# Sparse FFN blocks of 256 rows in plain float32, with the first layer's weights copied per block and the second FFN in one region

### What does this kernel compute?

```python
x = x + 0.5 * _L0_ffn_ref(_layernorm(x), ...)      # mixture of 8 experts, two chosen per token
x = x + _L0_attn_ref(_layernorm(x), ...)           # attention, 16 heads of 4, on the left half of x
x = x + 0.5 * _L0_ffn_ref(_layernorm(x), ...)      # the same mixture again

def _L0_ffn_ref(x, ...):                           # E = 8 experts, D = 128, H = 256
    logits = xt @ gate_w.T + gate_b
    top_v, top_i = jax.lax.top_k(logits, 2)
    h0 = einsum('td,ehd->eth', xt, w0) + b0
    h1 = einsum('td,ehd->eth', xt, w1) + b1
    act = h0 * silu(h1)
    out_all = einsum('eth,edh->etd', act, w2) + b2
    w = softmax(top_v)
    out = sum over the two chosen experts of w * out_all
```

### What was edited?

- **Blocks** have `SLOTS` = 256 rows of one expert; a step works on one block. The groups are cut into parts (3, 5, 6, 2). The first FFN keeps two tables. The second FFN's two parts share one region, so that part 3 goes on where part 2 stopped; part 2 lists only blocks that are full. By the formula in the diff the parts have 19, 27, 17 and 22 blocks: 46 steps for the first FFN, 39 for the second.
- **First layer** in plain float32: units on the partitions (so the product needs no transpose), the weights as the stationary operand, 256 columns of `xT` moving, 4 matmuls per block. The block's weights are copied from `w_table` to `w` by one SP DMA of 256 KB per block. Biases come as a column per block (`pe_cols`, `act_cols`) into the activation's bias and into a scalar of the DVE instruction. `pe_turn`, `act_turned`, `dve_xlo`, the split of W0 and W1 and the staged copy are gone.
- **Eviction** moves from DVE to ACT. In the second FFN ACT multiplies by the routing weight there; the weights travel in two more columns of `x_rows`, 132 in place of 130.
- **DMA shapes**: a partition holds two neighbouring rows, so `x` comes in one DMA per step.
- **POOL and SP order**: `pool_rstd` runs one group further ahead; in the second FFN the last group's sends stand between scatters; the x loads behind the first FFN's part change are issued as four together.
- **End**: all 16 batches are loaded after the last block, half of them on ACT's queue; each is added with two unscaled additions of 256 elements per partition.

```diff
-TURN_GROUPS = (3, 5, 5, 3)
-SLOTS = 128
+PART_GROUPS = (3, 5, 6, 2)
+REGION_OF = (0, 1, 2, 2)
+SLOTS = 256
+def part_blocks(part):
+    whole = [i for i in range(part + 1) if REGION_OF[i] == REGION_OF[part]]
+    rows, ragged = 2 * T * sum(PART_GROUPS[i] for i in whole), E * (SLOTS - 1)
+    earlier = sum(part_blocks(i) for i in whole[:-1])
+    return ((rows + ragged) // SLOTS if closed(part) else -(-(rows - ragged) // SLOTS)) - earlier
...
     def pe_first(pe, q):
-        for i in range(2):
-            pe.matmul(o, hi, streamed(w_table, e, W1H, 2 * HID), start=True, stop=False)
-            pe.matmul(o, hi, streamed(w_table, e, W1L, 2 * HID), start=False, stop=False)
-            pe.matmul(o, lo, streamed(w_table, e, W1H, 2 * HID), start=False, stop=False)
-            mm = pe.matmul(o, streamed(chosen, e, 0, P), b_table[:, 0:2 * HID], start=False, stop=True)
-        mm.then_inc(h_ready, 1)
+        pe.wait_ge(xT_done, q + 1)
+        pe.wait_ge(w_in[q % WR], 16 * (q // WR + 1))
+        for k in range(CH):
+            wait(pe, act_done, CH * (q - 2) + k + 1)
+            for w, at in enumerate((W1, W0)):
+                mm = pe.matmul(ps[:, q % 2 * 2 + k, w * SLOTS:(w + 1) * SLOTS], m["w"][:, q % WR, at + k * P:at + (k + 1) * P],
+                               m["xT"][:, q % 2], start=True, stop=True)
+            mm.then_inc(h_ready, 1)
...
+    def act_y(act, q):
+        act.wait_ge(y_ready, q + 1)
+        wait_out(act, q - YR)
+        if q < ONE:
+            nc.scalar.activation(m["y_tokens"][:, q % YR], ps[:, Y, 0:SLOTS]..., ACT.Copy).then_inc(y_copied, 1)
+        else:
+            act.wait_ge(to_ready, q - ONE + 1)
+            for i in range(2):
+                a = nc.scalar.activation(m["y_tokens"][:, q % YR, i], ps[:, Y, i * P:(i + 1) * P], ACT.Copy,
+                                         scale=m["weight"][:, q % IR, i:i + 1])
+            a.then_inc(y_copied, 1)
...
     def dve_act(dve, q):
+        for k in range(CH):
+            nc.vector.scalar_tensor_tensor(out=m["act"][:, q % 2, k], in0=ps[:, q % 2 * 2 + k, SLOTS:2 * SLOTS],
+                                           scalar=route["col"](part, at, CH + k), in1=m["silu"][:, q % 2, k],
+                                           op0=ALU.add, op1=ALU.mult).then_inc(act_done, 1)
...
     def sp_x(sp, q):
         wait(sp, xT_ready, q - XR + 1)
         wait(sp, to_ready, q - XR - ONE + 1)
-        for i in range(2):
-            sp.dma_start(m["x"][:, q % XR, i], x_rows[turn % 2][bass.ds(start[2 * q + i], SLOTS), :]).then_inc(x_in[q % XR], 16)
+        sp.dma_start(m["x"][:, q % XR], rows_of(x_rows[REGION_OF[part] % 2], start[q])).then_inc(x_in[q % XR], 16)
+        wait(sp, h_ready, CH * (q - WR + 1))
+        sp.dma_start(m["w"][:, q % WR], of_expert(w_table, owner[q], 0, WCOLS)).then_inc(w_in[q % WR], 16)
...
+        starts = [own.start] + [first_block(part) for part in range(1, SECOND) if first_block(part) in own]
+        late = [range(n, n + XR) for n in starts]
+        for ns in late:
+            if q == max(ns.start - AHEAD - 1, own.start - AHEAD):
+                for n in ns:
+                    sp_x(sp, n)
...
+            route["pool_rstd"](pool, 2)
             for g in range(GROUPS):
-                if g + 2 < EARLY:
-                    route["pool_rstd"](pool, g + 2)
                 route["pool_send"](pool, g, range(TG // 2))
-                if EARLY <= g + 2 < GROUPS:
-                    route["pool_rstd"](pool, g + 2)
+                if g + 3 < GROUPS:
+                    route["pool_rstd"](pool, g + 3)
                 route["pool_send"](pool, g, range(TG // 2, TG))
...
+    SENDS = ((LAST - 1, range(TG), None), (LAST, range(2), 2), (LAST, range(2, TG), 4))
...
-                if q == middle + HALF_OUT:
-                    blocks["out_to"](sp, middle)
-                    sp_load(sp, range(EARLIER))
-                if 0 <= q - middle - TAKE - 1 < EARLIER:
-                    sp_store(sp, q - middle - TAKE - 1)
             blocks["out_to"](sp, own.stop)
-            sp_load(sp, range(EARLIER, NB))
-            for b in range(EARLIER, NB):
-                sp_store(sp, b)
+            for b in range(0, NB, 2):
+                load(sp, b)
+            for b in range(0, NB, 2):
+                store(sp, b)
```

More of the change, by code:

```diff
@@ L52, in pair_turn, with closed, carried @@
[L52 to L61, removed]
+PART_GROUPS = (3, 5, 6, 2)
+REGION_OF = (0, 1, 2, 2)
+PARTS = len(PART_GROUPS)
+SLOTS = 256
+REGION = TOKENS + SLOTS
+LIMITS = TOKENS // SLOTS
+def closed(part):
+    return part == PARTS - 1 or REGION_OF[part + 1] > REGION_OF[part]
+def carried(part):
+    return part > 0 and REGION_OF[part - 1] == REGION_OF[part]
@@ L128, in macaron, with router @@
         second_ffn(nc, ctx, xs, out_dram, y_tokens, route, blocks)
-def router(nc, c, xs, const, ps, x_rows):
-    BANK = (7, 6, 7, 6, 7, 7, 7, 7) + (2,) * (GROUPS - 1) + (7,)
+def router(nc, c, xs, const, b_table, ps, x_rows):
+    BANK = tuple(6 if g % 2 and g < EARLY else 7 for g in range(GROUPS)) + (2,) * (GROUPS - 1) + (7,)
+    COLS_BANK = (0,) + (7,) * (PARTS - 3) + (2, 7)
     RX = 4
-    LIST_STEPS = 10
-    COUNTED = "an expert is the least of a count and E - 1, and no more rows are counted than a turn has"
+    COUNTED = "an expert is the least of a count and E - 1, and no more rows are counted than a region has"
     def sb(n, shape, dt=F32):
@@ L180, in bank, with closed_parts, listing @@
         return BANK[g]
+    def closed_parts(part):
+        return len([i for i in range(part) if closed(i)])
+    def listing(part):
+        return sum(8 + 3 * carried(i) + 3 * (not closed(i)) for i in range(part))
     def tile(g, t):
@@ L375, in dve_find @@
[L375 to L381 removed]
+        over_before = blocks
+        if carried(part):
+            nc.vector.tensor_tensor(ahead[:], blocks[:], ahead[:], ALU.subtract).then_inc(list_step, 1)
+            over_before, done = ahead, done + 1
+            dve.wait_ge(list_step, done + 1)
@@ new lines, in pe_cols, with act_cols @@
+    def pe_cols(pe, part):
+        n = BLOCKS[part]
+        pe.wait_ge(own_ready, part + 1)
+        for k in range(2 * CH):
+            mm = pe.matmul(ps[:, COLS_BANK[part], 128 + k * n:128 + (k + 1) * n], b_table[:, k * P:(k + 1) * P], own[:, 0:n],
+                           start=True, stop=True)
+        mm.then_inc(cols_ready, 1)
+    def act_cols(act, part):
+        n = BLOCKS[part]
+        act.wait_ge(cols_ready, part + 1)
+        nc.scalar.activation(cols[:, part, :, 0:n], ps[:, COLS_BANK[part], 128:128 + 2 * CH * n].rearrange("p (k j) -> p k j", j=n),
+                             ACT.Copy).then_inc(cols_done, 1)
@@ L597, in dve @@
+        dve.wait_ge(to_step, 3 * n + 3)
+        nc.vector.scalar_tensor_tensor(out=m["to"][:, q % IR], in0=const["dumped"], scalar=float(n * SLOTS),
+                                       in1=m["row"][:, q % 2], op0=ALU.add, op1=ALU.min)
+        nc.vector.tensor_tensor(m["weight"][:, q % IR], m["more"][:, q % 2], weights[:, :, 0], ALU.add).then_inc(to_ready, 1)
     def dve(dve, q, own, between):
@@ L1649, in _ @@
                     route["act_tanh"](act, LAST)
+                if q == begin + TOP + 5:
+                    route["act_cols"](act, PARTS - 1)
+            blocks["out_to"](act, own.stop)
+            for b in range(1, NB, 2):
+                load(act, b)
+            for b in range(1, NB, 2):
+                store(act, b)
         @block.gpsimd
```

573 lines of the change are left out of this document (307 added, 266 removed).

### What does the profiler show before the change?

How to read it: one execution, slowest core, us unless ns; L and a number is a source line. 1 busy time by engine, 2 the same in 40 slices (tenths; PEclk the granted TensorE clock), 3 DMA queues, 4 the chain that set the end, 5 groups by cost and what they waited for, 6 DMA issues and landing times. The chain is left out here.

```text
span 781.2 us, 15382 instructions
## 1 busy us (share of the span) xinstructions
PE 604.0 (77%) x4631; PEld 428.5 (55%) x4664; DVE 487.0 (62%) x1683; ACT 317.8 (41%) x670; POOL 386.1 (49%) x433
## 2 busy tenths in 40 slices
PE   3328999999911568888888888879964999989790
PEld 2226777878700235555555555545443777778670
DVE  5666674433322676888989888898523654434673
ACT  2203333333300026666666666556752333324230
POOL 4876760000057974454767674423324655535361
PEclk9999999999965558999999999999996999989995
DMA  9434434222111111111222121111102322324433
GB/s 296 94 82 110 117 100 110 73 74 74 35 49 49 54 51 51 46 48 47 74 61 65 61 67 46 48 45 39 51 15 62 79 79 71 92 59 119 158 105 134
DMA packets 68102, 60.30 MB, mean 77 GB/s; under 512 B 11256, under 2 KB 60056, under 8 KB 67224
## 3 DMA queue, kind: packets, MB, share of 16 engines
q1 hardware_dynamic: 57496, 40.67, 18.6%
q0 software_dynamic: 8704, 17.97, 7.4%
q10 hardware_dynamic: 1824, 0.69, 0.4%
HBM read 31.09 MB, written 27.84 MB: 75 GB/s over the span
## 5 line engine op out<-in xcount | busy, mean ns | idle before, releaser
L1073 DVE TENSOR_REDUCE attn_nm<-ps 128x2 f32<-128x512 f32 x256 | 169.4, 684 | 47.3 <-PE ps L778 45.3
L885 ACT ACTIVATE attn_pt<-ps 128x512 f32<-128x512 f32 x256 | 147.3, 596 | 72.1 <-PE ps L762 70.2
L778 PE MATMUL ps<-attn_ka,attn_qa 128*128 128x256 bf16 x512 | 107.7, 297 | 56.2 <-DVE attn_nm L1073 28.9
L331 POOL DMA_INDIRECT x_rows<-route_xn,route_rows x128 | 128.2, 1002 | 44.1 <-issue 35.8
L567 DVE TENSOR_TENSOR experts_act<-ps,experts_silu 128x512 f32<-128x512 f32 x80 | 55.3, 691 | 128.1 <-PE ps L514 101.3
L543 ACT ACTIVATE experts_silu<-ps 128x512 f32<-128x512 f32 x80 | 47.9, 599 | 187.5 <-PE ps L506 158.1
L614 POOL DMA_INDIRECT y_tokens<-experts_y_tokens,experts_to x80 | 78.6, 983 | 70.0 <-DVE experts_y_tokens L578 56.0
L762 PE MATMUL ps<-attn_qa,attn_ka 128*128 128x256 bf16 x512 | 100.3, 280 | 4.4 <-ACT attn_pt L885 2.4
L524 PE MATMUL ps<-w_table,experts_actT 128*128 x640 | 95.6, 286 | 1.9 <-DVE experts_y_tokens L578 1.8
L778 PEld LDWEIGHTS ps<-attn_ka,attn_qa 128*128 128x128 bf16 x512 | 40.4, 102 | 90.9 <-DVE attn_nm L1073 52.1
L524 PEld LDWEIGHTS ps<-w_table,experts_actT 128*128 128x128 f32 x640 | 85.8, 195 | 3.9 <-issue 2.8
(11 more groups left out here) (168 smaller groups left out, 1024.6 us busy)
## 6 DMA issues: line engine op xcount, KB each, us to landing
experts_x<-x_rows SPq DMA_DIRECT2D x160, 65.0 KB
y_rows<-experts_y_tokens SPq DMA_DIRECT2D x40, 128.0 KB, 1.8
second_y<-y_tokens SPq DMA_DIRECT2D x16, 256.0 KB, 4.2
kq_pieces<-attn_kqp SPq DMA_DIRECT2D x16, 192.0 KB
x_rows<-no_rows SPq DMA_DIRECT2D x32, 65.0 KB
x_rows<-route_xn,route_rows POOLq DMA_INDIRECT x128
out<-x_tokens SPq DMA_DIRECT2D x16, 128.0 KB, 1.8
x_tokens<-x SPq DMA_DIRECT2D x7, 256.0 KB, 8.8
```

The lines of the kernel that those rows point to most:

```text
L331: nc.gpsimd.indirect_dma_start(out=x_rows[group_turn(g)[0] % 2][:, :], out_offset=to, in_=xn[:, g % RX, t, :], in_offset=None).then_inc(se ...
L778: mm = pe.matmul(ps[:, SA[k], j * S:(j + 1) * S], qa[sl][:, h, qc * P:(qc + 1) * P], ka[sl][:, h, :], start=True, stop=True)
L885: nc.scalar.activation(pt[:, g % 2, j, :], ps[:, SBK[h % 2], :], ACT.Exp, scale=SCALE).then_inc(exp_done, 1)
L1073: nc.vector.tensor_reduce(nm[:, qc, 2 * pair:2 * pair + 2], ps[:, SA[k], :].rearrange("p (j t) -> p j t", t=S), AX.X, ALU.max, negate=True ...
```

### How fast was the old version?

| | |
|---|---|
| Median of 3 runs | 782.08 us |
| Time of the profiled execution | 782.99 us |
| Span of the profile (first to last instruction) | 781.2 us |
| Mean granted TensorE clock | 0.914 of full speed |
| PE matmul busy | 604.0 us, 77% of the span |
| DVE / POOL / ACT busy | 487.0 / 386.1 / 317.8 us |
| First FFN's first layer-one matmul | 62.3 us |
| Second FFN's first layer-one matmul | 596.7 us |
| Loads of the last batches issued | 767.2 us |

### Faster or slower?

Run time went down by 3.2%.

The changed kernel takes 758.13 us, the median of 4 runs (754.34 to 758.94), against 782.84 us (781.84 to 783.59), now the median of 4 runs, for the kernel before on the same chip: a ratio of 0.968, 95% interval 0.964 to 0.971, or 24.7 us less. The forecast was 750.7 us with 740 to 762 as its own range, so the time came out 7.4 us longer than forecast. The profiled execution took 757.83 us with a span of 756.1 us.

The account below looks back on a forecast made before the run. PE's program per step was taken to bound the FFNs' block loops. From 782.99 us, -8.5 (first FFN), -33.4 (second FFN) and +10.5 (end) gave 751.6, or 750.7 as the runs' median; own range 740 to 762.

Parts of the forecast that it names:

- The step: PE's program per block in both FFNs: 1.76 first layer, 0.22 transposes, 1.03 second layer, 3.01 us (2.93 to 3.25).
- Rival 1: First layer in both FFNs: float32 instruction costs 0.25 us, step 3.25, +20 us, total 771; chance 0.14.
- The part change of the first FFN: SP meets the new part's list at step 16; three shorter steps cover most of 7.75 us: +2 (0 to 6).
- The start: Before the first FFN's first block: weight splits gone, -2.0; one more root ahead of the last sends, +1.2; together -0.8.
- The second FFN: Steps -27.4, first wait +1.9, register loads +1.0, second wait gone -6.0, drain -2.9; sum -33.4 us.
- x late three times: Second FFN: SP's register loads of the experts' list beside the starts make x partly late three times, +1.0 us.
- Rival 2: Second FFN: x arrives late, at 6.4 us landing a step takes 4.1, +43 us, total 794; chance 0.11.
- Rival 3: Second FFN: POOL takes over, scatters at 3.4 us per step instead of 2.55, +15, total 766; chance 0.10.
- the first wait: Second FFN: PE waits while SP writes tails with x due; order kept, hiding steps 1.9 us shorter, +1.9.
- The end: After the last block: 16 batches instead of 6, transfers at 293 GB/s, additions hidden, 24.5 us against 14.0, +10.5.
- the stated bound of 20.5: Lower bound for the end's length in us, if the stores run wholly beside the loads.
- Attention: Between the FFNs: program unchanged apart from two small operations per list, forecast at no change.

Follow-up runs that it names:

- e13: Changed kernel with SP and PE reading the experts' list five values at a time instead of ten, rows not padded: 750.64 us, ratio 0.963.
- e1: Changed kernel with the tails of parts 1 and 3 issued two at a time in earlier SP steps instead of all eight at once: 747.81 us, ratio 0.962.
- e2: Changed kernel with part 1's tails, list and first x starting at SP's step 14 instead of 16: 747.96 us, ratio 0.962.
- e11: Changed kernel with four unused DVE subtractions put back where the kernel before split its first-layer weights: 757.14 us, ratio 0.973.
- a0: The changed kernel run once more without any edit, on a second chip: 755.76 us, ratio 0.971.
- e5: Changed kernel with every block's 256 KB of weights copied a second time into a buffer nobody reads: 763.31 us, ratio 0.982.
- e9: Changed kernel with tails issued earlier in both FFNs, part 1's list and x from step 14, part 3's list read in two halves ahead: 737.78 us, ratio 0.947.
- e6: Changed kernel with the end adding only one of each token's two rows, 16 additions instead of 32, loads and stores kept: 754.64 us, ratio 0.970.
- e10_all: The edits of e9 plus list rows padded to 32 values and read eight at a time, against the changed kernel: 734.25 us, ratio 0.943.

### Why was the prediction right in sum and wrong in one term?

**The step.** Forecast 3.01 us, measured 3.06. The instruction of 256 columns came at 0.2225 us where the earlier trace rows, scaled from 128 columns, gave 0.22, and the wave of attention 0.25. Rival 1 is out. The second layer took 1.06 and not 1.03. Over 83 steps the 0.05 us are 4.2 us.

**The part change of the first FFN.** This is the term that failed, as the prediction put it: "Three shorter steps cover most of that [...]. I put +2 (0 to 6)." It measured +10.95: the step with the wait has 12.83 us and the one behind it 4.24, where two have 6.12. The prediction had the 7.75 us from tails to x in its hand. What it did not do was to lay this against the moment at which PE wants that x. SP's step 16 starts when the y of block 14 is copied, at 116; PE wants the first x at 120.2. So 4 us cover it, not three steps of 3. And from tails to x it was 9.5 us and no longer 7.75, with two reads of 2.3 and 2.1 us where the earlier trace rows had a median of 1.14 for one. That median mixed two prices, 0.95 to 1.3 and 2.1 to 2.4 us for the same ten values. At this very place the kernel before had read its starts for 0.99 us (e13); the change's rows of 27 values, in place of 48, moved the read to the dear kind. The sum closes: 10.3 from 116.29 to 126.55, 2.2 to the transposes, less the 3.9 of cover, is 8.6 against the 8.38 measured. e1 moved the tails alone and took 5.0 us off that wait, e2 moved the start alone and took 6.4, and together they ended it.

**First FFN, the rest.** From 57.88 to 96.84 ten steps take 38.96 us, 8.4 more than ten of 3.06, because PE also routes three groups there. In the kernel before, everything beyond the bare steps was 6.2 us (149.7 less 143.5); after, outside the part change, it is 9.2. I had counted it at no change. One part of the 3.0 us is PE's reads of the list (1.4 us in the steps of 4.64 and 3.94, which are 4.09 and 3.06 with padded lists). The other 1.6 us lie in the first ten steps, where the kernel before took 42.52 us, 6.2 more than ten of 3.63. What makes it up was not tried.

**The start.** Forecast -0.8, measured -4.4. The 24th send comes 3.2 us earlier, and three pieces add up to it nearly. The splits that held sends in the kernel before are gone, 2.6 us by its own rows for two sends; the forecast had counted the first, at 2.0, and e11 shows that such DVE instructions do hold sends. The fourth root stands ahead of the last sends as forecast (45.71, 1.04 us and a gap), +1.2. And the root of group 2 itself came 1.55 us earlier (16.40 against 17.95), which the forecast lacked and no run took apart. The other 1.2 us lie between that send and PE, where the first block needs one x transfer instead of two; that this is the cause was not tested.

The Trainium skill (SBUF — State Buffer, Who interferes with whom) has a DVE instruction with two SBUF inputs contend with a GpSimd instruction that reads SBUF, and the one that comes second blocked until the first is done. The rows of e11 agree in kind: sends of 1.80 and 1.96 us beside pairs of DVE instructions that take 2.54 us together.

**The second FFN.** Forecast -33.4, measured -31.7 with the drain. Beyond its bare steps the stage holds 12.5 us, which is what the forecast's terms give (15.6 before, +1.9, +1.0, -6.0); the 1.9 us that are missing are the 0.05 us per step. One term was not seen, x late three times for +1.0: PE waited for x at the part change and, once, 0.8 us at the start. Rival 2 (x late in every step) would have shown in a0 and e5, and even with the second copy, some 790 kB per step, steps stayed near 3.06 and only single waits grew. Rival 3 needed ACT to wait for scatters in the long run; PE's waits for ACT there are 1.4 us in all. But the forecast took the first wait as given ("the order stays"), and e9 shows that it need not be: its 6 us and the low clock behind it went too.

**The end.** Forecast +10.5, measured +6.2. The mechanism was right in the main: e6 shows that the transfers hold the end at 19.0 us when DVE has half its work. But DVE was not hidden, as the forecast had it. After the first landing it works without a gap (32 additions, 741.13 to 753.92), and its full work costs the last 1.0 us. The size was off: 6.3 MB went mostly at 340 to 400 GB/s, not at the 293 of the earlier trace rows, and an addition took 0.42 us, not 0.35. 6.3 MB at 385 are 16.4 us, and with 2.5 until the rate is reached and a last store 19 to 20. The measured 20.2 lies below the stated bound of 20.5, and that bound does not follow from its terms: with the stores wholly beside the loads, 4.2 MB at 293 and 3 us give 17.3.

The 293 is a mean that includes the slow first microseconds of the launch. Finer stretches of the same trace of the kernel before had the better rate, so "no row of this trace reaches that rate" holds for 20 us stretches only:

```profile
8.00:10.00 2.00, 1.08 (x4) 0.71 (x4) 1.92 (x14) 0.09 (x1) 0.80 (x7) 1.00 1.05 409
10.00:12.00 2.00, 0.77 (x4) 0.53 (x5) 1.55 (x9) 0.51 (x1) 1.12 (x1) 1.00 1.01 405
```

The Trainium skill (DMA: Bandwidth & Descriptors, Bandwidth) has 341 GB/s for 1 MB and 425 for 16 MB, for single loads from HBM to SBUF issued from GpSimd. By its 341 the prediction's estimate was an end 3 us shorter. The measured rate of these loads and stores lies for the most part between its two figures, and it was the better guide than the row of the first 20 us.

**Attention** is 2.5 us shorter, forecast 0. In a0 and the experiments it varied by a few us too. This stays open.

### What carries over to other kernels?

When an edit moves the place where a queue meets a serial chain (tails, then register loads, then the first load), set two absolute times side by side: when the chain can begin, which the wait ahead of it decides, and when the consumer wants its result. "Three steps cover it" is not such a time. Take the chain apart as well: here all of it could be issued some steps earlier behind running work. And do not price a part of it by a median over unlike cases, nor a transfer by a mean over a stretch that contains a start-up: the reads had two prices, and the first 20 us two rates. Lists read into registers eight values at a time from padded rows cost, per read, a quarter to two fifths of what ten unpadded values did on SP, and about a quarter on PE.

### What was not expected of the hardware?

- **Register loads go by place as well as number.** Ten values at once cost 0.95 to 1.41 us where they began at a multiple of four values from the tile's start, and 2.06 to 2.68 us elsewhere (e13). Ten values of an unpadded list: 2.07 us in the median (0.97 to 2.26 for L504, the shortest with two values). Five unpadded: 1.06. Eight in rows padded to 32 values: 0.55 to 0.62. On PE, in the first FFN, the same reads took 3.17 us unpadded in the changed kernel and 0.75 padded (e10_all), both in the median. The Trainium skill (Runtime: NRT & Kernel Launch, Instruction fetch mechanics) has about 200 ns per register, for registers loaded from HBM; these are loaded from SBUF. The ten and five unpadded values come near that figure. Eight padded ones, at 70 ns each, and ten that begin at a multiple of four, at 95 to 141, don't.
- **A DVE stream without gaps is no proof that DVE sets the pace.** With half of its additions gone the end was only 1.0 us shorter.
- **The end's 6.3 MB of 128 KB and 256 KB transfers on two queues** ran at 340 to 400 GB/s, while the loads of the first 20 us ran at 290 in the mean (up to 409 over 2 us in the kernel before).
